# Graph layers of a four-layer network on one core: leaky ReLU as an activation, passes written out, and a new order of the work

**Profiler page.** One profiled execution on the slowest core, in us unless ns is written; L12 is line 12 of the kernel. 1 busy time (PEld: TensorE's weight loads), 2 busy tenths in 40 slices (PEclk: granted clock), 3 DMA queues, 4 the chain that ended last, 5 costly groups with the idle time before them and its releaser, 6 DMA issues.

```text
span 550.3 us, 12273 instructions
## 1 busy us (share of the span) xinstructions
PE 533.9 (97%) x4064; PEld 508.4 (92%) x4064; DVE 495.5 (90%) x1223; ACT 414.4 (75%) x927; POOL 462.1 (84%) x574
## 2 busy tenths in 40 slices
PE   8899999999999999999999999999999999999984
PEld 7799999999999999999999999999999998999883
DVE  5998989989899888999989998998989988899987
ACT  5587788687876878677876978868787687965675
POOL 4899998989988999889989889898998889582454
PEclk9999999999999999999999999999999999999998
DMA  8734012250042301332105411234003210200004
GB/s 312 247 102 135 2 39 82 94 172 19 19 125 84 133 19 38 119 110 95 38 19 152 138 34 38 72 99 172 19 19 118 92 59 2 59 20 2 0 1 152
DMA packets 25222, 44.73 MB, mean 81 GB/s; under 512 B 3184, under 2 KB 3824, under 8 KB 25200
## 3 DMA queue, kind: packets, MB, share of 16 engines
q1 hardware_dynamic: 25056, 44.19, 24.8%
q10 hardware_dynamic: 144, 0.26, 0.1%
HBM read 36.05 MB, written 8.39 MB: 81 GB/s over the span
## 4 chain that ended last, share of the span: by engine, by line
PE 84%; DVE 11%; issue 2%; ACT 1%; POOL 1%; DMA 1%; POOLq 0%; DVEq 0%
PE pair L293 37%; PE ring L283 13%; PE ring L285 12%; PE ring L284 12%; PE ring L362 2%; PE pair L283 2%; PE pair L284 2%; PE pair L285 2%; DVE stats_ L1223 2%; PE ring L386 1%; DVE ring L1305 1%; DMA P<-w_dram 1%; DVE fea_lo L1215 1%; DVE nod_lo L1263 1%; DVE X L1311 1%
## 5 line engine op out<-in xcount | busy, mean ns | idle before, releaser
L668 ACT ACTIVATE X<-X,nmr_,rstd_ 128x256 f32<-128x256 f32 x190 | 102.4, 592 | 47.5 <-POOL nmr_ L964 47.4
L947 POOL TENSOR_TENSOR rstd_<-powin_,minus_half 128x2 f32<-128x2 f32 (+1 forms) x124 | 98.9, 800 | 33.1 <-DVE nmean_ L1231 33.1
L1223 DVE BATCH_NORM_STATS2 stats_<-X 128x6 f32<-128x512 f32 x128 | 89.8, 706 | 1.2
L283 PE MATMUL ring<-adj_hi,nod_lo 128*128 128x256 f32 x256 | 73.4, 287 | 2.3 <-DVE nod_lo L1258 1.6
L283 PE MATMUL ring<-W_hi,fea_lo 128*128 128x256 f32 x256 | 72.4, 283 | 0.8 <-DVE fea_lo L1215 0.3
L285 PE MATMUL ring<-adj_hi,nod_hi 128*128 128x256 f32 x256 | 71.3, 279 | 0.0
L284 PE MATMUL ring<-adj_lo,nod_hi 128*128 128x256 f32 x256 | 71.3, 278 | 0.0
L284 PE MATMUL ring<-W_lo,fea_hi 128*128 128x256 f32 x256 | 71.0, 277 | 0.0
L285 PE MATMUL ring<-W_hi,fea_hi 128*128 128x256 f32 x256 | 71.0, 277 | 0.0
L585 ACT ACTIVATE fea_hi<-ring 128x512 fp32r<-128x512 f32 x96 | 56.6, 591 | 18.3 <-PE ring L285 12.4
L1215 DVE TENSOR_TENSOR fea_lo<-ring,fea_hi 128x512 fp32r<-128x512 f32 x96 | 63.7, 681 | 5.7 <-ACT fea_hi L585 5.6
(11 more groups left out here) (124 smaller groups left out, 1909.0 us busy)
## 6 DMA issues: line engine op xcount, KB each, us to landing
adj_in<-adjT_dram SPq DMA_DIRECT2D x64, 256.0 KB, 2.7
xT_in<-xT_dram SPq DMA_DIRECT2D x32, 256.0 KB, 3.6
X<-x_dram SPq DMA_DIRECT2D x32, 256.0 KB, 2.6
out_dram<-X SPq DMA_DIRECT2D x32, 256.0 KB, 2.0
P<-wk_dram SPq DMA_DIRECT2D x3, 256.0 KB, 3.8
P<-w_dram SPq DMA_DIRECT2D x2, 256.0 KB, 4.8
X<-bk_dram SPq DMA_DIRECT2D x3, 128.0 KB, 4.2
P<-w_dram ACTq DMA_DIRECT2D x1, 256.0 KB, 3.9
```

Of the source, the lines that this page charges most:

```text
L283: mm(o, lhs(1, t, i), rhs(0, t), start=t == 0, stop=False)
L668: half = nc.scalar.activation(nodes(target)[:, t, :], nodes(source)[:, t, :], ACT.Identity, scale=rstd[l][g][:, t:t + 1], bias=nmr[l][g][: ...
L947: tt(rstd[l][g][:, 0:n], powin[l][g][:, 0:n], minus_half[:, 0:n], ALU.pow).then_inc(rstd_ready[l], 1)
L1223: nc.vector.bn_stats(stats[l][g][:, :], by_turns(x3(g, last) if l == 3 else X[l][g])).then_inc(st_ready[l], 1)
```

**Old kernel.**

| | before |
|---|---|
| median of three runs | 552.0 us |
| profiled execution, its own time | 552.23 us |
| span of its trace | 550.3 us |
| TensorE (PE) busy | 533.9 us, 97% |
| VectorE (DVE) busy | 495.5 us, 90% |
| GpSimd (POOL) busy | 462.1 us, 84% |
| ScalarE (ACT) busy | 414.4 us, 75% |
| granted TensorE clock, mean | 0.996 |

**Reference program.**

```python
x = _layernorm(x + _L0_gnn_ref(x, adj, W, b))        # adj @ (x W + b) / sum(adj)
x = _layernorm(x + _L1_gnn_ref(x, adj, kernel))      # relu((adj @ x) W), masked rows
x = _layernorm(x + _L2_gnn_ref(x, adj, kernel, bias))  # relu(D (adj + I) D x W + bias), D = rsqrt of row sums
x = _layernorm(x + _L3_gnn_ref(x, adj, Wv, bv, aw, ab, Wk, bk))

def _L3_gnn_ref(X, A, Wv, bv, aw, ab, Wk, bk):
    d = Wv.shape[1]
    Xw = X @ Wv + bv
    sj = Xw @ aw[:d, 0]
    si = Xw @ aw[d:, 0]
    e = jax.nn.leaky_relu(sj[:, None, :] + si[:, :, None] + ab[0], negative_slope=0.2)
    alpha_matrix = A * jnp.exp(e)
    transition = alpha_matrix / (jnp.sum(alpha_matrix, axis=-1, keepdims=True) + 1e-12)
    H = jnp.zeros(X.shape[:-1] + (d,), dtype=X.dtype)
    Xk = X
    for k in range(Wk.shape[0]):
        H = H + Xk @ Wk[k] + bk[k]
        Xk = jnp.einsum('bij,bjd->bid', transition, Xk)
    return jax.nn.relu(H)
```

**Patch.** The two activations that copy a graph's scores from PSUM with a bias apply parametric ReLU with a slope of 0.2 instead of the identity. The step `leaky` of VectorE and its semaphore go, and the exponential waits for the scores themselves. The hardware loops of all five engines become loops of Python, so that all eight passes are written out with constant waits. The order of the steps in the lists of TensorE, ScalarE, GpSimd and VectorE changes in the beginning, in the middle pass and in the end; no step is added.

```diff
@@ sync (the same in the other four lists)
-            with sp.Fori(0, GROUPS - 2) as k:
+            for k in range(GROUPS - 2):
                 iteration(k, 2)
@@ scalar
             def logits(g, k):
                 act.wait_ge(s9_done, count(g, k))
                 for t in range(2):
-                    last = nc.scalar.activation(tmp[g][:, t * N:(t + 1) * N], ring[g][:, 0:N], ACT.Identity,
-                                                bias=wide(P0[g])[:, t, F:F + 1])
+                    last = nc.scalar.activation(tmp[g][:, t * N:(t + 1) * N], ring[g][:, 0:N], ACT.Prelu,
+                                                bias=wide(P0[g])[:, t, F:F + 1], alpha=0.2)
                 last.then_inc(s_ready, 1)
 
             def exp(g, k):
-                act.wait_ge(e_ready, count(g, k))
+                act.wait_ge(s_ready, count(g, k))
                 nc.scalar.activation(tmp[g][:, :], tmp[g][:, :], ACT.Exp).then_inc(ex_ready, 1)
 
@@ vector
                 tt(wide(P0[g]), pair[0][:, :, 0:FA], bk_bc[:, :].unsqueeze(1).to_broadcast([P, 2, FA]), ALU.add).then_inc(P0_ready, 1)
-
-            def leaky(g, k):
-                dve.wait_ge(s_ready, count(g, k))
-                stt(tmp[g][:, :], tmp[g][:, :], 0.2, tmp[g][:, :], ALU.mult, ALU.max).then_inc(e_ready, 1)
 
             def alpha_sum(g, k):
                 dve.wait_ge(s10_done, count(g, k))
@@ tensor, first_iteration
                 s1(3, 0, first=True)
                 s2(2, 0, first=True)
                 s2(3, 0, first=True)
+                s3(1, 0, first=True)
                 s3(0, 0, first=True)
                 attention_vectors()
-                s3(1, 0, first=True)
                 s3(2, 0, first=True)
                 s4(0, 0)
                 s4(1, 0)
+                s3(3, 0, first=True)
                 s4(2, 0)
-                s3(3, 0, first=True)
+                s4(3, 0)
                 s1(0, 1, first=True)
                 s1(1, 1, first=True)
-                s4(3, 0)
                 s1(2, 1, first=True)
                 s1(3, 1, first=True)
                 s5(0, 0, first=True)
@@ tensor, iteration
                 s6(2, k)
                 s6(3, k)
                 s2(0, k + 1)
+                s2(1, k + 1)
                 s7(0, k)
-                s2(1, k + 1)
                 s2(2, k + 1)
                 s2(3, k + 1)
                 s8a(0, k)
                 s8a(1, k)
                 s7(2, k)
                 s3(0, k + 1)
+                s9(1, k)
                 s8b(1, k)
                 s8a(2, k)
+                s3(1, k + 1)
                 s4(0, k + 1)
-                s9(1, k)
+                s7(3, k)
                 s9(2, k)
-                s7(3, k)
                 s8b(2, k)
-                s3(1, k + 1)
                 s3(2, k + 1)
                 s8a(3, k)
                 s8b(3, k)
@@ -483,13 +483,13 @@
                 s3(3, k + 1)
                 s10(2, k)
                 s10(3, k)
+                s4(3, k + 1)
                 s11(0, k)
-                s4(3, k + 1)
-                s1(0, k + 2)
                 s11(1, k)
                 s11(2, k)
+                s11(3, k)
+                s1(0, k + 2)
                 s1(1, k + 2)
-                s11(3, k)
                 s5(0, k + 1)
                 s1(2, k + 2)
                 s5(1, k + 1)
@@ tensor, last_iterations
                 s6(2, k)
                 s6(3, k)
                 s2(0, k + 1)
+                s2(1, k + 1)
                 s7(0, k)
-                s2(1, k + 1)
                 s2(2, k + 1)
                 s2(3, k + 1)
                 s8a(0, k)
                 s7(1, k)
                 s8b(0, k)
+                s9(0, k)
+                s7(2, k)
                 s8a(1, k)
-                s7(2, k)
-                s9(0, k)
                 s8b(1, k)
+                s9(1, k)
+                s8a(2, k)
+                s3(0, k + 1)
                 s7(3, k)
-                s8a(2, k)
-                s9(1, k)
+                s9(2, k)
                 s8b(2, k)
-                s9(2, k)
                 s8a(3, k)
-                s3(0, k + 1)
+                s4(0, k + 1)
                 s3(1, k + 1)
-                s3(2, k + 1)
                 s9(3, k)
                 s8b(3, k)
-                s4(0, k + 1)
                 s10(0, k)
+                s3(2, k + 1)
                 s10(1, k)
                 s4(1, k + 1)
                 s4(2, k + 1)
...
                 s7(1, k + 1, last=True)
                 s6(3, k + 1)
                 s8a(1, k + 1, last=True)
-                s9(0, k + 1)
                 s7(2, k + 1, last=True)
                 s8b(1, k + 1, last=True)
+                s8a(2, k + 1, last=True)
+                s9(0, k + 1)
                 s9(1, k + 1)
                 s7(3, k + 1, last=True)
-                s8a(2, k + 1, last=True)
                 s8b(2, k + 1, last=True)
                 s9(2, k + 1)
                 s8a(3, k + 1, last=True)
+                s8b(3, k + 1, last=True)
                 s9(3, k + 1)
-                s8b(3, k + 1, last=True)
                 s10(0, k + 1)
                 s10(1, k + 1)
                 s10(2, k + 1)
@@ scalar, iteration (its beginning)
 
             def iteration(k):
                 adj_hi_part(0, k + 1)
+                h_hi_part(0, k + 1)
                 adj_hi_part(1, k + 1)
-                h_hi_part(0, k + 1)
                 h_hi_part(1, k + 1)
                 h_hi_part(2, k + 1)
+                h_hi_part(3, k + 1)
                 adj_hi_part(2, k + 1)
-                h_hi_part(3, k + 1)
                 adj_hi_part(3, k + 1)
                 norm(2, 0, k)
-                xT_hi_part(0, k + 2)
                 z0(0, k + 1)
+                z0(1, k + 1)
                 from_ring(0, s7_done, k, fea_hi, x3T_hi_ready)
-                z0(1, k + 1)
                 z0(2, k + 1)
                 norm(2, 1, k)
                 z0(3, k + 1)
                 from_ring(1, s7_done, k, fea_hi, x3T_hi_ready)
+                norm(2, 2, k)
                 x1_hi(0, k + 1)
-                norm(2, 2, k)
                 logits(0, k)
...
@@ vector, iteration (its beginning)
             def iteration(k):
                 y2(0, k)
                 y2b(0, k)
+                h_lo_part(0, k + 1)
                 statistics(2, 0, k)
-                h_lo_part(0, k + 1)
+                h_lo_part(1, k + 1)
                 variance_eps(2, 0, k)
-                h_lo_part(1, k + 1)
                 h_lo_part(2, k + 1)
+                h_lo_part(3, k + 1)
                 y2(1, k)
-                h_lo_part(3, k + 1)
+                sums0(0, k + 1)
                 y2b(1, k)
-                sums0(0, k + 1)
...
```

More of the change, by code:

```diff
@@ L576, in _ @@
             first_iteration()
-            with pe.Fori(0, GROUPS - 2) as k:
+            for k in range(GROUPS - 2):
                 iteration(k)
@@ L690, in first_iteration @@
                 h_hi_part(1, 0, first=True)
+                xT_hi_part(3, 0)
                 adj_hi_part(2, 0, first=True)
-                xT_hi_part(3, 0)
                 adj_hi_part(3, 0, first=True)
+                w1_hi()
                 h_hi_part(2, 0, first=True)
                 h_hi_part(3, 0, first=True)
+                x1_hi(0, 0)
+                x1_sum(0, 0)
+                x1_hi(1, 0)
+                x1_sum(1, 0)
                 xT_hi_part(0, 1)
@@ L748, in iteration @@
                 from_ring(1, s7_done, k, fea_hi, x3T_hi_ready)
+                norm(2, 2, k)
                 x1_hi(0, k + 1)
-                norm(2, 2, k)
                 logits(0, k)
                 p12(0, k)
+                from_ring(2, s7_done, k, fea_hi, x3T_hi_ready)
+                from_ring(0, s3_done, k + 1, fea_hi, t1_hi_ready)
+                logits(1, k)
+                x1_hi(1, k + 1)
+                exp(0, k)
                 x1_sum(0, k + 1)
-                from_ring(2, s7_done, k, fea_hi, x3T_hi_ready)
+                p12(1, k)
+                exp(1, k)
+                norm(2, 3, k)
+                xT_hi_part(0, k + 2)
                 xT_hi_part(1, k + 2)
[L756 to L762, removed]
-                logits(2, k)
[L764 to L770, removed]
+                x1_hi(2, k + 1)
+                alpha_hi_part(0, k)
+                logits(2, k)
                 diag_hi(0, k + 1)
                 from_ring(1, s3_done, k + 1, fea_hi, t1_hi_ready)
+                from_ring(3, s7_done, k, fea_hi, x3T_hi_ready)
+                x1_sum(1, k + 1)
+                p12(2, k)
+                alpha_hi_part(1, k)
                 exp(2, k)
+                xT_hi_part(2, k + 2)
+                xT_hi_part(3, k + 2)
+                x1_sum(2, k + 1)
+                x1_hi(3, k + 1)
                 from_ring(2, s3_done, k + 1, fea_hi, t1_hi_ready)
-                x1_sum(2, k + 1)
-                alpha_hi_part(1, k)
-                alpha_hi_part(2, k)
                 p12(3, k)
-                x1_hi(3, k + 1)
```

(202 more changed lines are left out.)

276 lines of the change are left out of this document (125 added, 151 removed).

**After the run.** Change in run time: -0.48%.

The changed kernel takes 549.35 us (median of five runs, 548.14 to 550.79) against 552.0 us before; the ratio is 0.9952, with a 95% interval of 0.9933 to 0.9971. It is 2.65 us faster, where 5.0 us were forecast.

What follows compares the result with a forecast made beforehand. The prediction took TensorE to bound the kernel in the passes. From 552.0 us it subtracted 3.5 us for the pass beginnings and 1.5 us for the ends, giving 547.0 us, range 541.0 to 551.5.

Steps and rivals of the forecast that it cites:

- the term of 3.5 us for the passes: At pass beginnings, feeding 60 matmuls of L293 in time saves 0.6 us a pass, about 4 us over seven, counted 3.5.
- Taking the leaky ReLU off VectorE only relieves an engine whose waits are hidden behind matmuls: In the passes, removing 32 leaky operations from VectorE relieves an engine whose waits matmuls already hide; no gain counted.
- Writing the passes out should alter little: The already written-out stretch from 464 to 500 us issues matmuls every 0.129 us, the loop's rate; no gain counted.
- In the ends, without the last leaky step and with a reordered beginning, 1.5 us: In the ends, removing the last leaky ReLU (0.70 us on the chain), with the reordered beginning, gives some 1.5 us.
- The rival that ScalarE must reload function tables: On ScalarE, two table reloads per graph between scores and exponentials add some 70 us, giving about 565 us; slower 0.09.

**Why the prediction was right on the time and wrong on most of the way to it.**

The forecast was 547.0 us, faster; measured were 549.35 us, 2.65 us faster than 552.0 instead of 5.0, inside the range of 541.0 to 551.5 us. Its direction was right. Of its sum, the term of 3.5 us for the passes measured 1.3 us, all in the seventh; and an effect of 15 us, which it put at nothing, is there twice with opposite signs. That the total came out inside the range is in part luck.

- **Main cause.** The gain is that of the new order in the last two passes: they take 99.0 us in the trace after and 101.3 us before, 1.3 us less in the seventh pass and 1.0 us less behind it. With the whole change but the old order in the beginning and the last two passes, the kernel took 551.81 us (ratio 0.9981, 0.9959 to 1.0003). With the old order in the middle passes instead it took 565.51 us, and its last two passes stayed short, at 99.6 us. Which single move of the lists brings how much of the gain wasn't taken apart further.
- **Taking the leaky ReLU off VectorE only relieves an engine whose waits are hidden behind matmuls: this the forecast said, and put it at nothing.** This step failed, and it is the largest effect of the case. With parametric ReLU and the old order everywhere the kernel took 567.36 us, 15.3 us more than with the passes written out alone (552.07 us). The new order of the middle pass is worth as much the other way (567.36 to 551.81 us). The two cancel, which nothing in the forecast foresaw and which is why the six middle passes take 65.3 to 65.6 us each in both traces, but for one of 67.2 us after.
- **The mechanism of those 15.3 us.** Operations of VectorE with two inputs in SBUF, and tensor-scalar operations on 128x2 elements there, were held until an operation of GpSimd ended. One on 128x2 elements took 1.12 us where it takes 0.16 us. Removing the leaky step moved VectorE's list, and let GpSimd's multiplication of the exponentials with the adjacency start earlier in it, so that more of these operations met a long one of GpSimd. In one middle pass that was read through, five of them grew by 4.0 us on the chain that ended last; 1.5 us of it used up the head start that VectorE had won, and the pass became 2.6 us longer. TensorE waited 11.0 us in all for `nod_lo` and 3.7 us for `alpha_lo`, two lo parts that VectorE makes and TensorE multiplies with. The Trainium skill, page "SBUF — State Buffer", section "Who interferes with whom", says that VectorE and GpSimd share a pair of SBUF ports under an exclusive lock, that an operation of VectorE with two SBUF inputs contends with one of GpSimd that reads SBUF, and that one with at most one SBUF input outside the two-port modes doesn't. The traces agree for the large operations: `alpha_lo`, with two inputs in SBUF, grew from 763 to 930 ns in the mean from before to after, `fea_lo` with one input in PSUM stayed at 681 ns, and the statistics with one input in SBUF were never held. The small ones have one input in SBUF and were held too, ending 0.02 us after GpSimd's multiplication in one case; whether they run in a two-port mode no run here shows.
- **It isn't the work or the wait alone.** With parametric ReLU and the old order, putting an operation of the leaky step's size back on VectorE, with the exponential not waiting for it, made 577.14 us. Taking the work away but keeping the exponential's wait for VectorE made 561.2 us. So neither has a price of its own.
- **An order that feeds the matmuls at the start of a pass in time saves 0.6 us a pass, counted as 3.5 us.** The stalls were there, and in the six middle passes the gain wasn't. The 60 matmuls of line 293 at the start of a pass took 7.67 us before. After, one middle pass has them in 2.86 + 4.42 = 7.28 us, 0.4 us less:

```profile
315.35 2.86 PE pair L293 x24
318.21 0.44 PE ring L362 x4
318.65 4.42 PE pair L293 x36
```

  It comes back at other places: near the end of the pass before, at 306.93 us, a matmul with `nod_lo` starts 0.49 us after the one before it, where 0.12 us is usual; at the same place in each of the six middle passes it is 0.39 to 0.49 us.

```profile
306.44 0.28 PE L285 MATMUL ring<-adj_hi,nod_hi 128*128 128x256 f32 x1
306.93 0.36 PE L283 MATMUL ring<-adj_hi,nod_lo 128*128 128x256 f32 x1 [0.21 <-DVE X L1307]
```

  So this term, 3.5 us for seven passes, measured nothing in six of them: the middle passes are as long as before, and with the new order there but not in the ends the kernel took 551.81 us. In the seventh it measured 1.3 us (66.4 to 65.1 us), where such small stalls fell from 2.5 to 0.9 us in all; 0.5 us of this lies at the start of the pass, as forecast.
- **"Writing the passes out should alter little."** Right: 552.07 us, ratio 0.9999 (0.9977 to 1.002).
- **In the ends, without the last leaky step and with a reordered beginning, 1.5 us.** Half right in its mechanism. Behind the seventh pass the kernel is 1.0 us shorter (34.8 to 33.8 us), and the beginning shows no difference that exceeds its own spread; with the gain of the seventh pass, which the forecast counted elsewhere, the order of the ends is worth 1.6 to 2.5 us. The forecast put its gain on the last leaky step of the chain (0.70 us). But the kernels with parametric ReLU and the old order in the ends have last passes of 101.0 to 101.4 us, against 101.3 us before and 101.9 us with the passes written out alone, so that the removal of the leaky step brought between nothing and 0.9 us there. What helped was the order: TensorE no longer waits 0.9 us for `P`, a product of the last layer, ahead of its last transposes.
- **The rival that ScalarE must reload function tables, for 565 us.** They weren't reloaded: the two activations with parametric ReLU take 477 ns each in the median, against 474 ns with the identity, and the traces before and after hold one table load each.

**What to carry to other kernels.**

Where VectorE and GpSimd are both busy over 80%, as here, removing work from VectorE can make a kernel slower, since it changes which of their operations meet. Judge such an edit by the starts of GpSimd's operations and of VectorE's operations with two inputs in SBUF or small tensor-scalar ones, around what the critical engine waits for, and lay out the two lists anew together with it. Before counting a gain on an engine whose matmuls overlap, read the distances between their starts; and before crediting a large rewrite for a small net gain, take its parts one at a time, as two parts of this one are 15 us each and cancel.

**What the runs showed of the hardware that was not expected.**

- A tensor-scalar operation of VectorE on 128x2 fp32 elements in SBUF can last until GpSimd's operation ends, up to 1.34 us (`nmean` at 409.42 us after, usually 0.15 us). Busy time of VectorE hides this: it counts as work.
- GpSimd's normalisation of 128x256 elements (line 970) has a mean of 749 ns before and 617 ns after. VectorE held it in turn: before, 21 of its 64 operations last over 0.2 us longer than usual (0.55 us), and all 21 holds end about 0.12 or 0.20 us ahead of the end of an operation of VectorE with two inputs in SBUF, in 11 cases the leaky step. After, 9 are held. So the leaky step cost GpSimd time as well.
- Parametric ReLU with a bias costs ScalarE what the identity costs (477 and 474 ns for 128x256 from PSUM).
- Straight code for eight passes instead of a loop costs nothing in time that can be seen (552.07 us, ratio 0.9999). The trace after shows 58 transfers of instructions where the one before shows 22.
